# A three-stage Macaron block on one core: one run of transposes per pass, other PSUM banks and another order at the hand-over

## The diff under test

- In a pass TensorE issues all three `gates_c` products ahead of the product with Wo (two before, the third after the transposes of `y_rows`). Then the transposes of `y_rows` (t2), `z_rows` (t1), `ro` (t3) and H row t+3 (`th`) follow one another; `th` of row t+2 stood before the `gates_c` products. The third matmul of each x-product alone waits for `x_lo`; all nine waited.
- In the last pass two of the three `gates_c` products move ahead of t2.
- VectorE does `front1` of row t+3 after `x_lo` and ahead of `low_a`; before, `front1` of row t+2 stood between the scan and the statistics. TensorE's v product of the next pass waits for it, as the H transposes of rows 4 to 7 now use the bank of v.
- At the hand-over the H rows 0 to 2 are transposed into banks of their own, and `out1_x(4)` moves ahead of the first `out1_c`.
- In the first recurrence, from t = 1 on, the two batch-norm statistics of the first half move ahead of the wait for the gates.

```diff
@@ -94,6 +94,7 @@
         ps_half = [bank[2:5], bank[5:8]]
         ps_k, ps_v, ps_r, ps_o = bank[1], bank[2], bank[3], bank[4]
         ps_gate = bank[5:8]
+        ps_th = bank[2:5] + bank[0:1] + bank[2:3] * 4
         ps_last = bank[1:5] + bank[0:1] + bank[5:8]
 
 
@@ -582,10 +583,12 @@
                     cols = slice(hf * HALF, (hf + 1) * HALF)
                     if ahead and hf == 0:
                         wait(dve, f"x{t + 3}_loaded", 16)
+                        for n in range(0 if t else 2, 2):
+                            bn_part(X[:, t + 3], 0, 1 - par, n, "bn0")
                     wait(dve, f"gate1_{hf}", GATES * (t + 1))
                     forget(t, cols, ps_c, ps_c).then_inc(s(f"fc1_{hf}"), 1)
-                    if ahead:
-                        for n in range(NT)[half_tiles(hf)]:
+                    if ahead and hf == 1:
+                        for n in range(2 if t else 0, NT):
                             bn_part(X[:, t + 3], 0, 1 - par, n, "bn0")
                     wait(dve, f"fc1_{hf}", t + 1)
                     wait(dve, f"ig1_{hf}", t + 1)
@@ -615,7 +618,7 @@
                 wait(dve, "th", t + 1)
                 wait(dve, "res1", t - 1)
                 wait(dve, "z1", t - 1)
-                v_e.scalar_tensor_tensor(out=flat(x1[:, par]), in0=ps_t[:], scalar=0.5, in1=flat(X[:, t]),
+                v_e.scalar_tensor_tensor(out=flat(x1[:, par]), in0=ps_th[t][:], scalar=0.5, in1=flat(X[:, t]),
                                          op0=ALU.mult, op1=ALU.add).then_inc(s("x1"), 1)
 
             def stats1(t, par):
@@ -682,8 +685,6 @@
                     wait(dve, "o_mm", t)
                     v_e.tensor_tensor_scan(s_sb[:], decay[:, 0:1].to_broadcast([P, N]), kv[:], 0.0,
                                            ALU.mult, ALU.add).then_inc(s("scan"), 1)
-                if nxt2 and before2:
-                    front1(t + 2, par)
                 if nxt2 and before:
                     stats1(t + 2, par)
                 if now:
@@ -695,6 +696,8 @@
                     wait(dve, "x2_hi", tp + 1)
                     v_e.tensor_tensor(x_lo[:, tp], ps_t[:], x_hi[:, tp].bitcast(F32),
                                       ALU.subtract).then_inc(s("x2_lo"), 1)
+                if before and t + 3 < T:
+                    front1(t + 3, qpar)
                 if nxt:
                     low_a(t + 1, qpar)
                 if now:
@@ -839,17 +842,17 @@
 
             def th(t):
                 wait(pe, "h1", t + 1)
-                if t < 4:
-                    wait(pe, "x1", t)
-                    if t >= 2:
-                        wait(pe, "a_hi", t - 1)
-                else:
-                    wait(pe, "x2_lo", t - 3)
-                transpose4(ps_t, H[:, t].rearrange("p (n d) -> p n d", n=NT)).then_inc(s("th"), 1)
+                if t == 3:
+                    wait(pe, "a_hi", 2)
+                elif t > 3:
+                    wait(pe, "kv", t - 2)
+                transpose4(ps_th[t], H[:, t].rearrange("p (n d) -> p n d", n=NT)).then_inc(s("th"), 1)
 
             pe.wait_ge(s("gate1_0"), GATES * T)
             for t in range(3):
                 out1_x(t)
+            pe.wait_ge(s("gate1_1"), GATES * (T - 1) + 1)
+            out1_x(4)
             pe.wait_ge(s("c1_lo0"), T)
             pe.wait_ge(s("c1_lo1"), T)
             out1_c(0)
@@ -858,17 +861,18 @@
             out1_c(2)
             th(1)
             pe.wait_ge(s("gate1_1"), GATES * T)
-            for t in range(3, 5):
-                out1_x(t)
-                out1_c(t)
+            out1_x(3)
+            out1_c(3)
+            out1_c(4)
             out1_x(5)
+            out1_c(5)
 
             def t1(t, par):
                 wait(pe, "z1", t + 1)
                 if t == 0:
                     wait(pe, "z1_rest", 1)
                 if t < 2:
-                    wait(pe, "x1", t + 2)
+                    wait(pe, "a", t)
                 else:
                     wait(pe, "r", t)
                 ps = ps_t if t < 2 else ps_r
@@ -882,7 +886,6 @@
                          False, True).then_inc(s(done), 1)
 
             t1(0, 0)
-            out1_c(5)
             th(2)
             out1_x(6)
             pe.wait_ge(s("pad_ready"), 1)
@@ -911,17 +914,19 @@
                     wait(pe, "k", t)
                     mixed(ps_k[:], 0, par, "k_mm")
                     wait(pe, "kv", t)
+                    if t == 0:
+                        wait(pe, "x1", 3)
+                    elif t >= 2 and nxt2:
+                        wait(pe, "x1", t + 3)
                     mixed(ps_v[:], 1, par, "v_mm")
                     mixed(ps_r[:], 2, par, "r_mm")
                     if t == 0:
                         t1(1, 1)
                         out1_c(6)
-                    elif nxt2 and t > 1:
-                        th(t + 2)
                 if now:
                     if before:
                         wait(pe, "c2_lo", tp)
-                        gates_c(tp, (0, 1))
+                        gates_c(tp, range(GATES))
                     wait(pe, "scan", t + 1)
                     wait(pe, "x2", t)
                     t_e.matmul(ps_o[:], w_t[:, 11], s_sb[:], start=True, stop=True).then_inc(s("o_mm"), 1)
@@ -929,34 +934,38 @@
                     if not now:
                         for n in range(3):
                             out2_x(n)
+                        wait(pe, "c2_lo", tp)
+                        gates_c(tp, (0, 1))
                     wait(pe, "y2", tp + 1)
                     if not now:
                         wait(pe, "y2_rest", 1)
-                    if nxt2:
-                        wait(pe, "x1", t + 3)
+                    if t == 1:
+                        wait(pe, "x1", 4)
                     else:
                         wait(pe, "x2_lo", tp)
                     transpose4(ps_t, y_rows[:, qpar]).then_inc(s("t2"), 1)
                     if not now:
                         out2_x(3)
-                if now and before:
+                if before and not now:
                     gates_c(tp, (2,))
-                elif before:
-                    wait(pe, "c2_lo", tp)
-                    gates_c(tp, range(GATES))
                 if nxt and before:
                     t1(t + 1, qpar)
                 if t == 0:
                     out1_x(7)
                 if now:
                     attention_rows(t)
+                if before and t + 3 < T:
+                    th(t + 3)
                 if t == 0:
                     out1_c(7)
                 if before:
-                    wait(pe, "x2_lo", tp + 1)
+                    wait(pe, "x2_hi", tp + 1)
                     for g in range(GATES):
-                        product3(ps_gate[g][:], wx_hi[:, g], wx_lo[:, g], x_hi[:, tp], x_lo[:, tp],
-                                 tp == 0, True).then_inc(s("gate2_mm"), 1)
+                        t_e.matmul(ps_gate[g][:], wx_hi[:, g], x_hi[:, tp], start=tp == 0, stop=False)
+                        t_e.matmul(ps_gate[g][:], wx_lo[:, g], x_hi[:, tp], start=False, stop=False)
+                        wait(pe, "x2_lo", tp + 1)
+                        t_e.matmul(ps_gate[g][:], wx_hi[:, g], x_lo[:, tp], start=False,
+                                   stop=True).then_inc(s("gate2_mm"), 1)
 
             def out2_x(t):
```

## The program it belongs to

```python
def ffn(x, ...):                      # x: (8, 512, 128); the 8 sequences are the steps t
    c = in_c                          # one state per row: 512 x 128
    for xt in x:
        f = sigmoid(xt @ wf.T + c @ uf.T + bf)
        i = sigmoid(xt @ wi.T + c @ ui.T + bi)
        g = tanh(xt @ wc.T + c @ uc.T + bc)
        c = f * c + i * g
    return tanh(x @ wo.T + c @ uo.T + bo)       # the final c serves every t

def attn(x, ...):
    xn = layernorm(x) * ln_w + ln_b
    prev = shift_by_one_row(xn)
    k, v, r = [(xn * tm + prev * (1 - tm)) @ W.T for tm, W in ...]
    S = scan(decay, k * v)            # S_n = sigmoid(decay_w) * S_(n-1) + (k * v)_n along the 512 rows
    return x + sigmoid(r) * (S @ Wo.T)

x = x + 0.5 * ffn(layernorm(x))       # first
x = x + attn(layernorm(x))            # second
x = x + 0.5 * ffn(layernorm(x))       # third
```

## Baseline

| | before |
|---|---|
| median of 3 runs | 175.17 us |
| the profiled execution's own time | 175.1 us |
| span of its profile | 173.3 us |
| PE busy | 159.2 us, 92% |
| DVE busy | 130.0 us, 75% |
| ACT busy | 110.4 us, 64% |
| POOL busy | 107.3 us, 62% |
| granted TensorE clock | full in all 40 slices |

### Its profile

The page is one execution under the profiler, slowest core; times in us unless marked ns, Lnnn a source line. Parts: engine busy times, 40 slices in busy tenths (PEclk is TensorE's granted clock), DMA queues, the critical chain, the costliest instruction groups (busy, mean ns, idle before and its releaser), DMA issues.

```text
span 173.3 us, 2904 instructions
## 1 busy us (share of the span) xinstructions
PE 159.2 (92%) x865; PEld 126.2 (73%) x865; DVE 130.0 (75%) x377; ACT 110.4 (64%) x226; POOL 107.3 (62%) x201
## 2 busy tenths in 40 slices
PE   6879899999989899979999999999999999699991
PEld 2569798899857586848778688786876866477780
DVE  2997999886857466688969969789696686816354
ACT  3578898889534645688667686694766843514560
POOL 1895578665712889899978798899795350800000
PEclk9999999999999999999999999999999999999999
DMA  6930000000000000000000000000000000000066
GB/s 183 357 127 0 6 2 0 2 4 0 0 2 4 0 0 0 0 0 4 2 0 0 0 2 6 0 0 0 0 0 4 0 0 0 4 0 0 4 242 242
DMA packets 2897, 5.18 MB, mean 30 GB/s; under 512 B 449, under 2 KB 449, under 8 KB 2881
## 3 DMA queue, kind: packets, MB, share of 16 engines
q1 hardware_dynamic: 2592, 4.72, 7.6%
q10 hardware_dynamic: 288, 0.27, 0.4%
HBM read 2.89 MB, written 2.10 MB: 29 GB/s over the span
## 4 chain that ended last, share of the span: by engine, by line
PE 52%; POOL 14%; DVE 14%; issue 11%; ACT 5%; DMA 2%; DVEq 0%; POOLq 0%; ACTq 0%
PE bank L735 12%; PE bank L737 11%; PE bank L736 11%; PE bank L741 9%; PE bank L927 5%; POOL ig L411 4%; POOL sc L350 3%; DVE s_sb L683 2%; DVE bn L482 2%; DMA X<-x 2%; DVE kv L680 1%; DVE X L703 1%; PE bank L976 1%; PE bank L979 1%; PE bank L977 1%
## 5 line engine op out<-in xcount | busy, mean ns | idle before, releaser
L165 ACT ACTIVATE y_rows<-X,sc 128x128 f32<-128x128 f32 x54 | 22.3, 484 | 15.0 <-POOL sc L324 12.7
L735 PE MATMUL bank<-c_hi,wc_hi 128*128 128x256 f32 (+1 forms) x71 | 25.2, 354 | 0.7 <-DVE c_lo L600 0.7
L736 PE MATMUL bank<-c_hi,wc_lo 128*128 128x256 f32 (+1 forms) x71 | 23.1, 325 | 0.0
L737 PE MATMUL bank<-c_lo,wc_hi 128*128 128x256 f32 (+1 forms) x71 | 23.1, 325 | 0.0
L425 POOL TENSOR_SCALAR res<-x,sc 128x128 f32<-128x128 f32 x32 | 21.0, 665 | 0.6 <-POOL sc L331 0.4
L735 PE MATMUL bank<-a_hi,mix_hi 128*128 128x512 f32 x48 | 19.1, 399 | 0.0
L736 PE MATMUL bank<-a_hi,mix_lo 128*128 128x512 f32 x48 | 19.0, 396 | 0.0
L737 PE MATMUL bank<-a_lo,mix_hi 128*128 128x512 f32 x48 | 19.0, 395 | 0.0
L322 POOL TENSOR_TENSOR sc<-sc,minus_half 128x4 f32<-128x4 f32 x16 | 17.9, 1122 | 1.3
L411 POOL TENSOR_TENSOR ig<-gate 128x256 f32<-128x256 f32 x16 | 11.8, 737 | 10.2 <-ACT gate L214 9.1
L214 ACT ACTIVATE gate<-bank,v_cols 128x256 f32<-128x256 f32 x42 | 16.6, 468 | 2.2 <-PE bank L737 2.2
(11 more groups left out here) (120 smaller groups left out, 406.1 us busy)
## 6 DMA issues: line engine op xcount, KB each, us to landing
X<-x SPq DMA_DIRECT2D x8, 256.0 KB, 5.2
out<-X SPq DMA_DIRECT2D x8, 256.0 KB, 2.0
w_t<-weights SPq DMA_DIRECT2D x2, 256.0 KB, 5.2
w_t<-weights ACTq DMA_DIRECT2D x1, 256.0 KB, 3.8
v_cols<-vectors ACTq DMA_DIRECT2D x1, 5.5 KB, 3.1
```

The lines of the kernel that those rows point to most:

```text
L165: i = sc_e.activation(dst[:, n], src[:, n], ACT.Identity, scale=sc[:, ln, par, scale_at, n:n + 1], bias=sc[:, ln, par, bias_at, n:n + 1])
L735: t_e.matmul(dst, w_hi, r_hi, start=start, stop=False)
L736: t_e.matmul(dst, w_lo, r_hi, start=False, stop=False)
L737: return t_e.matmul(dst, w_hi, r_lo, start=False, stop=stop)
```

## Measured

The edit saved 0.71% of the run time.

The changed kernel takes 174.46 us (median of 13 runs, 173.6 to 176.36) against 175.2 us (median of 13 runs); the ratio is 0.9929, with a 95% interval of 0.9904 to 0.9954. So the kernel is faster, by about 1.2 us (0.8 to 1.7 by the interval). The ratio compares the fast runs alone, without the slow one of 176.36 us; the two medians lie only 0.7 us apart. Either difference is less than half of the 2.7 us that was forecast, and the median lies just above the range's upper bound of 174.4 us.

The account below looks back on a forecast made before the run. TensorE was taken as full in most passes, so removed waits count: 0.4 + 1.35 + 0.8 + 0.4 = 2.95 us of 175.17, some turning into waits for c_lo, so 172.5 us, range 171.0 to 174.4.

Parts of the forecast that it names:

- The step that failed: Four intervals between the Wo products of passes 1 and 5: TensorE's own work becomes the limit, `front1` fills VectorE's wait; 0.65 us.
- The hand-over: Start of the mixed products: with its own bank for the H transpose, the first can follow `a_lo`; 0.6 us, 0.4 kept.
- The serial loop of the late passes: Passes 5 to 7: z_rows transposes start about 0.7 us earlier without c products between; 0.35 us for each of two intervals.
- The last pass: Two c products placed ahead of t2 delay it by some 0.5 us but leave 1.4 us less behind it; 0.8 us.
- The statistics: First recurrence: the moved statistics leave the path of its state; 0.4 us, the least certain term.
- The danger named: `front1` ahead of `low_a` delays `a_lo` in passes 1 to 4, up to 0.7 us each; about 175.9 us; slower 0.06.
- grouping transposes: TensorE in the passes: the change takes away no matmul, so nothing was expected from the grouping itself.

## Review

### Why the prediction was wrong in size

**The direction was right, and the size was not.** It said 172.5 us, 2.7 us less than before. The kernel took 174.46 us, with a ratio of 0.9929 (1.2 us less). Its five quickest runs took about 173.7 us, 1.4 us less than the 175.1 us of the five quickest of before.

**The step that failed** is the one that gave 0.65 us to the four intervals between the Wo products of passes 1 and 5. (A pass is one turn of the loop over the sequences, and its Wo product the mark from which it is measured here.) It took TensorE's own work as the new limit there. They took 45.19 us before and 45.86 after, 0.67 us more. All of the loss lies between passes 1 and 2: 12.29 us against 11.24. The main cause of the shortfall is that the normalised rows of sequence 0 (`y_rows`) came late in pass 1. Their last scalar, a GpSimd multiplication that takes 0.20 us, started during VectorE's scan and ended with it, after 0.86 us. With the rows made independent of that multiplication the interval was 11.42 us, and the kernel took 172.81 us (ratio 0.9848, 0.9782 to 0.9914). With GpSimd freed 1 us earlier, by one instruction for the residual tile of sequence 1 in place of four, it was 11.27 us, and the kernel took 172.75 us (ratio 0.9854, 0.9826 to 0.9883). The prediction followed TensorE and VectorE through the passes, and GpSimd's chain stands nowhere in it.

**The hand-over** was given 0.4 us, since the first mixed product need not wait for a bank. It is 0.3 us shorter up to the Wo product of pass 1. But the scans come earlier by that much and GpSimd's chain does not, so the scans fall on its multiplications: one took 1.17 us, the next 0.86, where they had ended just before. With the old hand-over put back those two took 0.20 us each, and the interval between passes 1 and 2 was 11.33 us. The trace makes the new hand-over a net loss of about 0.6 us. The measured times agree in direction (ratio 0.9891 without it, 0.9929 with it), but their intervals overlap.

**A smaller part of the same step** is TensorE's own work, which was put too low. The intervals from pass 2 to pass 5 now take 11.19 us each, and TensorE's rows show no wait in them, so its own work is the limit there, as the prediction said. Four such intervals would be 44.76 us, only 0.43 less than before and not 0.65. One term of that is a product that was not counted: with the third c product moved ahead, the interval between passes 1 and 2 holds one product more, 0.70 us of TensorE's time. Without the late rows, with the old hand-over, the four intervals took 44.89 us, 0.3 us less than before.

**The serial loop of the late passes** was right: the z_rows transposes come earlier, the wait for the scan goes, and two intervals went from 22.68 to 21.85 us, 0.83 less where 0.70 was forecast. With the third c product put back behind the y_rows transposes the distances returned to 11.37 and 11.31 us. In the earlier passes the same edit kept VectorE waiting for the H transposes, and the kernel's whole gain was gone (ratio 1.0012); that loss is one of this mixed order, which neither kernel has, and not the worth of the product's move.

**The last pass** was right: 1.0 us, where 0.8 was forecast. With its old order put back alone the kernel loses 1.04 us in the trace.

**The statistics** of the first recurrence were given 0.4 us and are worth nothing: with them back in their old place the kernel's ratio is 0.9933, and that stage takes 36.79 us, against 36.81 and 36.87 in two kernels with them moved.

**The danger named**, `front1` (VectorE's making of the next x1) delaying `a_lo`, did not occur in the changed kernel: it starts 0.12 us behind `x_lo` in pass 3 and fills a gap. TensorE's rows agree that grouping transposes gives nothing by itself: the set of four for `y_rows`, followed by another set, takes 0.43 us before the change and 0.44 after.

The terms as measured are 0.31 (hand-over), -0.67 + 0.83 (passes), 1.00 (last pass) and 0 (statistics), in all 1.47 us, where 2.95 was added up; they agree with the 1.4 us by which the five quickest runs fell. Of the 1.48 us that are missing 1.32 belong to the four intervals and 0.4 to the statistics, and the late passes and the last one gave a little more than forecast. The median shows less than 1.4 us. Four of the 13 runs have a mean clock of 0.989 or 0.99 and took 174.4 to 174.9 us. Four others took 174.46 us and more with a mean clock of 0.996 to 1.0, and for them the cause stays open; the listed clock alone does not rule out a slow start, as a trace of the kernel with the old hand-over ran at half speed until 14.3 us with a listed clock of 1.00. TensorE's program near the start was not changed, the kernel with the statistics put back has runs with a clock of 0.99 too, and the kernel of before has some with 0.986 and times of 175.4 to 175.7 us.

### What to carry to other kernels

Follow every chain that ends in a pass, that of the engine off the path too: here a gain of 0.3 us on TensorE moved a scan onto a 0.2 us GpSimd instruction, and cost 0.96 us. Where one stretch of a trace shows an instruction at two durations, look for what runs beside it before taking the shorter as its cost. When products move from one side of a mark to the other, count them anew in every interval, the first and the last above all.

### What the runs showed of the hardware

A GpSimd multiplication that started during VectorE's `TENSOR_TENSOR_SCAN` (128x512, 1.22 us) ended with the scan in these traces. The 128x4 multiplication takes 0.20 us alone and 1.17, 0.86 and 0.88 us under a scan; the four residual instructions take 1.76 us alone and 2.51 to 2.74 with a scan among them. It is not the scan alone: in the changed kernel a 128x4 GpSimd instruction of 0.20 us, started while VectorE added two 128x512 tiles into `c` (117.54 to 118.23 us), took 0.65 us and ended at 118.29. The Trainium skill, "SBUF — State Buffer", section "SBUF: two separate sides", says that VectorE and GpSimd share a pair of ports as an exclusive lock, held for the whole instruction, and that a VectorE operation with two SBUF inputs takes it against a GpSimd operation that reads SBUF. The scan reads two SBUF tensors, and the common ends in these traces (67.00 and 67.00, 75.76 and 75.77) agree.

TensorE's clock was at half from some 9.4 to 12.8 us in the changed kernel's profiled execution, after a start in pieces with idle times of 0.3 and 0.59 us, and other executions of the same program have a mean clock of 1.0. The first c product of step 1 came at 15.14 us with it, and at 13.50 and 13.61 us in two traces of variants whose clock was full. The Trainium skill, "TensorE: Matmul & The Clock Gate", section "Part 1: The HAM clock gate (the "warmup" mystery)", describes two states of 1.2 and 2.4 GHz, chosen by how busy the array has lately been; the 0.50 and 1.00 of these rows agree. The listed clock can miss such a spell: in the kernel with the old hand-over it reads 1.00, yet until 14.3 us three products of 256 columns took 0.78 us, as at a clock of 0.50, and not 0.44. So compare the spacing of TensorE's rows as well.
